# Residual rows copied by ScalarE into the output projection's PSUM bank, in place of two float32 identity products of the last attention round

## The chip, the cores and the metric

The kernel runs on all 8 cores of one Trainium2 chip, as one program with other data on each core. Four cores share one of the two sequences; each owns 128 of its 512 tokens. No core talks to another. The metric is the device time of the slowest core in microseconds (us).

## The reference, cut to what matters

One macaron block on x of 2 x 512 x 512 in float32. The weights `ln_w` scale the rows inside both feed-forward steps, which share all weights.

```
x = x + 0.5 * ffn(layernorm(x))        # inner 1792, SiLU gate
x = x + attention(layernorm(x))        # 32 query heads, 8 key/value heads, 128 wide
x = x + 0.5 * ffn(layernorm(x))

attention: qkv = n @ w_qkv
           p   = softmax(q k' / sqrt(128) - slope * sqrt(distance)), causal
           out = (p v) @ w_o           # w_o is 4096 x 512
```

The middle line is the one that matters here: the x before attention (the residual) is added to a sum over 32 heads of products with `w_o`.

## The kernel before, in words

**Numbers.** Every float32 operand of a product is split into a high part rounded to fp32r and a low part that holds the rest. A product is three fp32r matmuls: high by high, high by low, low by high. ScalarE makes the high parts and VectorE or GpSimd the low parts, for the weights too, which arrive as panels of 128x1024 (512 KB) in a ring of five buffers `raw`. SyncE issues the loads; the load of a panel waits until the low part of the panel five places earlier has been made.

**Stages.** The first feed-forward step is done for all 512 tokens of the sequence (each core repeats it). `add_ffn` on VectorE adds its result to x; `x_added` counts the four token tiles, the core's own (`x_own`) first. The rows are then normalised and turned by TensorE (`turn`, idx 4 to 7), which writes them into PSUM banks; `turn_parts(7)` spreads the last tile over two banks, 7 and 3. ScalarE (`n_high`) and VectorE (`n_low`) take the high and low parts out.

**Attention** goes in rounds `i` from -2 to 7 (`ROUNDS`), one key/value head with its four query heads per round, written out by hand as a software pipeline (lines 1213 to 1248). Round i has, on TensorE in this order: scores of round i + 1; `turn_probs(i, 0)` and `(i, 1)`, which transpose the normalised probabilities; the projection of queries of round i + 2; `turn_probs(i, 2)`; the output projection `project_out(i - 1)`; `weigh_values(i)`, probabilities by values into `o_bank`; then keys and values of round i + 2. The last two rounds have no projections of queries, keys and values left, so pieces of `project_out` are put between the other steps.

**Output projection.** `project_out(g)` adds four heads, three matmuls of 512 columns each, into `y_bank`, which is PSUM bank 7 and stays open from round 1 to the end of attention. It waits for `o_hi_done` ahead of everything and for `o_lo_done` ahead of its first low-part matmul, the third of the call. The very first matmul starts the accumulation (`start=g == 0 and h == 0`).

**Residual.** `add_residual(half)` multiplies 256 columns of `x_own` by the identity matrix in float32 and adds them to `y_bank`. Half 0 is the first thing after the transposes of `turn_probs(7, 1)`; half 1 stands between `project_out(6)` and `project_out(7)`. The profile shows each as two matmul records.

**Last round on the other engines.** ScalarE: `pt_high(7, n)` takes the transposed probabilities of part n out of PSUM (for n = 2 the small copy `pt_last` first), then `o_high(7)`. VectorE: `o_low(6)`, then `pt_low(7, 0)`, `(7, 1)`, `(7, 2)`, then `o_low(7)`. `turn_probs(7, 2)` goes into the PSUM bank that `pt_low(7, 0)` has to leave first. `weigh_values(7)` needs `pt_hi_done` and `pt_lo_done` of each part; its third part (j = 2) is that of `turn_probs(7, 2)`.

**After attention.** `out_done` 8 lets VectorE take the statistics of `y_bank` (`stats(8)` at line 881, recorded at L670); TensorE turns the centred rows and runs the second feed-forward step for the core's own 128 tokens in seven pairs of inner panels (`gate_up2`, `turn_h2`, `down2`). ScalarE there casts the next weights between its SiLUs, in one queue.

Of the kernel before, what the change touches and what calls it, by code (L numbers as in the profile page):

```python
# [16 lines left out]
NB, SEQ, D = 2, 512, 512  # L17
P = 128
KT = D // P
# [7 lines left out]
NG, GH = 8, 4  # L27
# [86 lines left out]
def macaron_program(nc, x_in, w_gu, w_d, ln_w, w_k, w_v, w_q, w_o, dist_in, out):  # L114
    ctx = ExitStack()
    with ctx:
        def sem(name):
            return ctx.enter_context(nc.semaphore(name))
# [6 lines left out]
        def place(name, shape, dt, at=None):  # L125

            size = 4
            for n in shape[1:]:
                size *= n
            where = cursor[0] if at is None else at  # L130
            if at is None:
                cursor[0] += (size + 31) // 32 * 32
                assert cursor[0] <= base + arena_bytes, (name, cursor[0] - base, arena_bytes)
            return nc.alloc_sbuf_tensor_at(name, shape, dt, offset=where)

        ident = place("ident", [P, P], F32)
# [13 lines left out]
        x_own = place("x_own", [P, D], F32)  # L150
# [73 lines left out]
        half = 4 * 2 * P  # L224
# [7 lines left out]
        o_hi = [place(f"o_hi{n}", [P, GH, QT, SHARE], F32R) for n in range(2)]  # L232
        o_lo = [place(f"o_lo{n}", [P, GH, QT, SHARE], F32R) for n in range(2)]
# [5 lines left out]
        bank = [ctx.enter_context(nc.psum_tensor(f"bank{n}", [P, 512], F32)) for n in range(8)]  # L239
        ffn_y, ffn_g, ffn_u = bank[0:4], bank[4:6], bank[6:8]  # L240
        pj_bank, s_bank, pt_bank, o_bank, y_bank = bank[0:2], bank[2:4], bank[4:6], bank[6], bank[7]
# [3 lines left out]
        def turn_parts(idx):  # L245

            if idx == 1:
                return [(bank[1], slice(0, 2)), (bank[7], slice(2, KT))]
            if idx == 2 * QT - 1:
                return [(bank[7], slice(0, 2)), (bank[3], slice(2, KT))]  # L250
            return [(turn_bank[idx], slice(0, KT))]

        def parts_to(idx):
# [8 lines left out]
        def vector_stats(idx):  # L262
# [14 lines left out]
        gu_done, silu_done, h_done, h_hi_done, h_lo_done, down_done, y_done, x_added = (  # L277
            sem(n) for n in ("gu_done", "silu_done", "h_done", "h_hi_done", "h_lo_done", "down_done", "y_done", "x_added"))
# [8 lines left out]
        gu2_done, silu2_done, h2_done, t2_done, h2_hi_done, h2_lo_done, d2_done, result_done = (  # L287
            sem(n) for n in ("gu2_done", "silu2_done", "h2_done", "t2_done", "h2_hi_done", "h2_lo_done", "d2_done",
                             "result_done"))
        pairs_added = sem("pairs_added")  # L290
        table_loaded, warm_set = sem("table_loaded"), sem("warm_set")
        first_high, first_low = sem("first_high"), sem("first_low")
        last_xc_done, last_turned, last_hi_done, last_lo_done, x_kept = (
# [4 lines left out]
        def low_signal(panel):  # L298

            return (low_dve_done if panel in LOW_ON_DVE else low_pool_done), low_count(panel)  # L300

        def out_weights(g):
            n = max(0, g - (NG - 3))
            return wo_hi[n], wo_lo[n]
# [151 lines left out]
        def _(act):  # L456
# [29 lines left out]
            def n_high(idx):  # L486
                a = idx % QT
                for part, (psum, ks) in enumerate(turn_parts(idx)):
                    act.wait_ge(turned, parts_to(idx - 1) + part + 1)
                    src = psum[:, :].rearrange("p (k n) -> p k n", k=KT)[:, ks, :]  # L490
                    if idx < QT:
                        for k in range(ks.start, ks.stop):
                            act.activation(n_hi[:, k, a * P:(a + 1) * P], psum[:, k * P:(k + 1) * P], ACT.Copy,  # L493
                                           scale=lnw_col[:, k:k + 1]).then_inc(n_hi_done, 1)
                    elif a == 0:
                        act.copy(own_hi[:, ks, :], src).then_inc(n_hi_done, 1)
                    else:
                        src = psum[:, :].rearrange("p (k t r) -> p k t r", k=KT, t=QT)[:, ks, :, :]
                        act.copy(by_block(n_hi)[:, ks, :, a, :], src).then_inc(n_hi_done, 1)
# [90 lines left out]
            act.activation(table_warm[:, 1:2], half_power[:, 0:1], ACT.Exp).then_inc(table_loaded, 1)  # L590


            for a in range(QT - 1):
                n_high(QT + a)
            q_copy(0)
# [323 lines left out]
        def _(pe):  # L919
# [16 lines left out]
            def ready(panel):  # L936
                pe.wait_ge(*low_signal(panel))
# [62 lines left out]
            def down(c, a):  # L1000
                rows = slice(a * P, (a + 1) * P)
                d = c // 2 % 2
                return three(ffn_y[a][:, :], h_hi[c % HELD][:, rows], h_lo[c % HELD][:, rows], d_hi[d][:, c % 2, :],
                             d_lo[d][:, c % 2, :], c == 0, c == NC - 1)
# [27 lines left out]
            def project_q(g, between=None, at=KT // 2):  # L1032
                dst = free_bank(("q", g))
                for k in range(KT):
                    if k % 2 == 0:
                        ready(("q", g, k // 2))
                    if k == at and between is not None:
                        between()
                    ins = three(dst[:, :], own_hi[:, k, :], own_lo[:, k, :], wq_hi[:, k, :], wq_lo[:, k, :], k == 0,
                                k == KT - 1)  # L1040
                ins.then_inc(q_done, 1)
# [22 lines left out]
            def score(g, t):  # L1064
                u = QT * g + QT - 1 - t
                w = (t + 1) * P
                if t == QT - 1:
                    pe.wait_ge(k_lo_done, g + 1)
                    pe.wait_ge(q_lo_done, g + 1)
                if u >= 2:  # L1070

                    pe.wait_ge(biased, u - 1)
                dst = s_bank[u % 2][:, 0:w]
                if t == 0:
                    ins = pe.matmul(dst, q_first[:, :], k_first[:, :], start=True, stop=True)
                else:
                    ins = three(dst, q_hi[:, t - 1, :], q_lo[:, t - 1, :], k_hi[:, 0:w], k_lo[:, 0:w], True, True)
                ins.then_inc(s_done, 1)
# [36 lines left out]

            def project_out(g, heads=range(GH)):
                w_hi, w_lo = out_weights(g)
                pe.wait_ge(o_hi_done, g + 1)
                for h in heads:
                    if h % 2 == 0:  # L1120
                        ready(("o", g, h // 2))
                    flat = lambda t: t[:, h, :, :].rearrange("p t r -> p (t r)")
                    pe.matmul(y_bank[:, :], flat(o_hi[g % 2]), w_hi[:, h, :], start=g == 0 and h == 0, stop=False)  # L1123
                    pe.matmul(y_bank[:, :], flat(o_hi[g % 2]), w_lo[:, h, :], start=False, stop=False)  # L1124
                    if h == heads[0]:
                        pe.wait_ge(o_lo_done, g + 1)
                    ins = pe.matmul(y_bank[:, :], flat(o_lo[g % 2]), w_hi[:, h, :], start=False,  # L1127
                                    stop=g == NG - 1 and h == GH - 1)
                if heads[-1] == GH - 1:
                    ins.then_inc(out_done, 1)  # L1130

            def add_residual(half):

                cols = slice(half * D // 2, (half + 1) * D // 2)
                pe.matmul(y_bank[:, cols], ident[:, :], x_own[:, cols], start=False, stop=False)

            def warm_up(n):
                for _ in range(WARM_UP[n]):
# [43 lines left out]
            for c in range(NC):  # L1182
# [3 lines left out]
                for d in [] if c < 2 else [0, 1] if c == 2 else [c - 1] if c <= FIRST_HELD else []:  # L1186
                    down_ready(d)
                    for a in range(QT):
                        ins = down(d, a)
# [10 lines left out]
            for a in range(2, QT):  # L1200
                for c in range(FIRST_HELD, NC):
                    ins = down(c, a)
# [10 lines left out]
            for i in ROUNDS:  # L1213
                if -1 <= i < NG - 1:
                    score(i + 1, 3)
                    score(i + 1, 2)
                if i >= 0:
                    turn_probs(i, 0)
                    turn_probs(i, 1)
                if i == -1:  # L1220
                    project_q(1)
                if -1 <= i < NG - 1:
                    score(i + 1, 1)
                    score(i + 1, 0)
                if 0 <= i < NG - 2:
                    project_q(i + 2, between=lambda: turn_probs(i, 2))
                    if i:
                        project_out(i - 1)
                elif i == NG - 2:
                    project_out(i - 1, range(2))  # L1230
                    turn_probs(i, 2)
                    project_out(i - 1, range(2, GH))
                elif i == NG - 1:
                    add_residual(0)
                    project_out(i - 1, range(1))
                    turn_probs(i, 2)
                    project_out(i - 1, range(1, 2))
                if i >= 0:
                    weigh_values(i)
                if i == NG - 1:  # L1240
                    project_out(i - 1, range(2, GH))
                    add_residual(1)
                if -2 < i < NG - 2:
                    turn_q(i + 2)
                if i + 2 < NG:
                    project_k(i + 2)
                    project_v(i + 2)
# [131 lines left out]
```

## Time and profile before

| what | us |
|---|---|
| median of 3 timed runs | 299.47 (298.78 to 299.55) |
| the profiled execution's own time | 299.93 |
| span of its slowest core, core 5 | 298.2 |
| spans of all cores | 295.7 to 298.2 |
| TensorE busy, core 5 | 292.3 (98%) |
| VectorE, ScalarE, GpSimd busy | 134.9, 162.9, 158.0 |

Stretches of core 5, in us from the start of the span: first feed-forward step to 125.9, turns and first projections to 133.6, attention to 262.5 (the last round from 252.7), norm and second feed-forward step to 296.0, then the output. The profiled execution took 1.7 us more than the span of its slowest core, for what lies around it.

How to read it: the records are of one execution, on one core. Matmul records overlap, since the engine is pipelined; the distance between two starts is what one costs, not its length. PEld is TensorE's weight load, which runs ahead of its matmul. A row in square brackets gives the idle time ahead of an instruction and who ended it.

### The profile page before, as it was taken

To read this page: it belongs to the slowest core of one execution; us is meant where nothing else is said; L and a number is where in the kernel's file an instruction comes from. 1 tells how busy PE (TensorE), PEld (TensorE's weight loads), DVE (VectorE), ACT (ScalarE), POOL (GpSimd) and SP (SyncE) were. 2 spreads that over 40 slices of the span, in tenths; PEclk is the share of its full clock that TensorE was granted. 3 is DMA by queue.
4 is the path that set the end of the run, shared out by engine and by line. 5 is a ranking of instruction groups with operands and counts; after the bars stand their busy time and mean duration, and the time that the engine had idled before them with its cause. 6 is when DMAs were issued, how large, how long until landed. Compare 5 with 4: busy or idle time off the path is not lost.

```text
span 298.2 us, 4123 instructions; the slowest of 8 cores (295.7 to 298.2 us)
## 1 busy us (share of the span) xinstructions
PE 292.3 (98%) x1552; PEld 250.4 (84%) x1552; DVE 134.9 (45%) x283; ACT 162.9 (55%) x320; POOL 158.0 (53%) x89
## 2 busy tenths in 40 slices
PE   8799999999999999999999999999999999999996
PEld 8698888888888888879888888898989898878885
DVE  1856311010111113683446536367535548357663
ACT  1656333134445443245695777747865758577731
POOL 0844905366685853236098098725955274369400
PEclk9999999999999999999999999999999999999999
DMA  5954524223463644002135338460756266248900
GB/s 146 329 195 149 201 74 140 71 85 130 131 179 119 208 141 141 2 0 77 66 112 179 133 91 270 132 214 20 254 150 200 84 149 206 70 142 228 330 7 35
DMA packets 12259, 41.68 MB, mean 140 GB/s; under 512 B 1488, under 2 KB 1744, under 8 KB 12240
## 3 DMA queue, kind: packets, MB, share of 16 engines
q1 hardware_dynamic: 11952, 41.16, 44.2%
q10 hardware_dynamic: 288, 0.26, 0.3%
q8 instruction: 12, 0.20, 0.3%
q14 instruction: 7, 0.06, 0.1%
HBM read 41.16 MB, written 0.26 MB: 139 GB/s over the span
## 4 chain that ended last, share of the span: by engine, by line
PE 94%; DMA 2%; ACT 1%; DVE 1%; issue 0%; POOL 0%; ACTq 0%; POOLq 0%
PE bank L921 24%; PE bank L923 23%; PE bank L922 23%; PE bank L1090 3%; PE bank L1127 2%; PE bank L1123 2%; PE bank L1124 2%; PE bank L978 2%; DMA x_own<-x_dram 2%; PE bank L1105 1%; PE bank L1113 1%; PE bank L1049 1%; PE bank L944 1%; ACT n_hi L493 1%; PE bank L1107 1%; PE bank L929 1%
## 5 line engine op out<-in xcount | busy, mean ns | idle before, releaser
L401 POOL TENSOR_TENSOR gu_lo<-raw,gu_hi 128x1024 fp32r<-128x1024 f32 x18 | 45.1, 2512 | 45.4 <-ACT gu_hi L484 45.4
L401 POOL TENSOR_TENSOR wq_lo<-raw,wq_hi 128x1024 fp32r<-128x1024 f32 x16 | 38.6, 2428 | 37.0 <-ACT wq_hi L484 37.0
L921 PE MATMUL bank<-n_hi,gu_hi 128*128 128x512 f32 (+1 forms) x104 | 39.6, 381 | 0.0
L922 PE MATMUL bank<-n_lo,gu_hi 128*128 128x512 f32 (+1 forms) x104 | 39.6, 381 | 0.0
L923 PE MATMUL bank<-n_hi,gu_lo 128*128 128x512 f32 (+1 forms) x104 | 39.6, 381 | 0.0
L714 DVE TENSOR_TENSOR hf<-bank,silu 128x512 f32<-128x512 f32 x14 | 9.7, 691 | 65.6 <-ACT silu L504 65.6
L504 ACT ACTIVATE silu<-bank 128x512 f32<-128x512 f32 x14 | 8.4, 600 | 47.6 <-PE bank L923 46.7
L921 PE MATMUL bank<-d_hi,h_hi 128*128 128x512 f32 (+1 forms) x72 | 28.2, 392 | 0.0
L923 PE MATMUL bank<-d_hi,h_lo 128*128 128x512 f32 (+1 forms) x72 | 27.7, 384 | 0.0
L922 PE MATMUL bank<-d_lo,h_hi 128*128 128x512 f32 (+1 forms) x72 | 27.6, 384 | 0.0
L484 ACT CAST gu_hi<-raw 128x1024 fp32r<-128x1024 f32 x22 | 22.9, 1056 | 3.3 <-DMA raw<-w_gu_dram 3.3
L923 PEld LDWEIGHTS bank<-n_hi,gu_lo 128*128 128x128 f32 x104 | 19.6, 188 | 3.8
L922 PEld LDWEIGHTS bank<-n_lo,gu_hi 128*128 128x128 f32 x104 | 19.6, 188 | 3.7
L921 PEld LDWEIGHTS bank<-n_hi,gu_hi 128*128 128x128 f32 x104 | 19.6, 188 | 3.7
L541 ACT ACTIVATE scores<-scores,neg_max 128x512 f32<-128x512 f32 (+3 forms) x32 | 17.8, 561 | 6.7 <-DVE neg_max L756 6.7
L756 DVE CUSTOM_DVE_ANT_0 scores<-bank,dist 128x512 f32<-128x512 f32 (+3 forms) x32 | 14.4, 486 | 12.0 <-PE bank L923 12.0
L773 DVE TENSOR_TENSOR pt_lo<-bank,pt_hi 128x512 fp32r<-128x512 f32 (+2 forms) x24 | 13.2, 555 | 13.5 <-ACT pt_hi L550 13.3
L921 PE MATMUL bank<-wv_hi,n_hi 128*128 128x256 f32 x64 | 18.1, 283 | 0.0
L923 PE MATMUL bank<-wv_hi,n_lo 128*128 128x256 f32 x64 | 18.1, 283 | 0.0
L922 PE MATMUL bank<-wv_lo,n_hi 128*128 128x256 f32 x64 | 18.1, 283 | 0.0
L401 POOL TENSOR_TENSOR wo_lo<-raw,wo_hi 128x1024 fp32r<-128x1024 f32 x7 | 16.9, 2410 | 0.0
L484 ACT CAST wq_hi<-raw 128x1024 fp32r<-128x1024 f32 x16 | 16.2, 1067 | 0.0
(188 smaller groups left out, 748.9 us busy)
## 6 DMA issues: line engine op xcount, KB each, us to landing
raw<-w_gu_dram SPq DMA_DIRECT2D x23, 512.0 KB, 4.2
raw<-w_q_dram SPq DMA_DIRECT2D x16, 512.0 KB, 4.2
raw<-w_o_dram SPq DMA_DIRECT2D x16, 512.0 KB, 4.4
raw<-w_d_dram SPq DMA_DIRECT2D x12, 512.0 KB, 4.4
raw<-w_k_dram SPq DMA_DIRECT2D x4, 512.0 KB, 4.3
raw<-w_v_dram SPq DMA_DIRECT2D x4, 512.0 KB, 4.1
raw<-w_gu_dram SPq DMA_DIRECT2D x2, 256.0 KB, 6.7
x_others<-x_dram SPq DMA_DIRECT2D x2, 256.0 KB, 7.7
```

The lines of the kernel that those rows point to most:

```text
L401: pool.tensor_tensor(lo, raw[w % RING][:, :], f(hi), ALU.subtract).then_inc(low_pool_done, 1)
L484: act.copy(panel_parts(panel)[0], raw[w % RING][:, :]).then_inc(high_done, 1)
L504: act.activation(silu[c % 2][:, :], ffn_g[c % 2][:, :], ACT.Silu).then_inc(silu_done, 1)
L541: act.activation(s, s, ACT.Exp, bias=neg_max[:, g % 2, t:t + 1], scale=-1.0, accum_out=row_sum[:, g % 2, t:t + 1]).then_inc(exp_done, 1)
L714: dve.tensor_tensor(hf[c % 2][:, :], ffn_u[c % 2][:, :], silu[c % 2][:, :], ALU.mult).then_inc(h_done, 1)
L756: dve.tensor_tensor_reduce(scores[g % 2][:, SCORE_AT[t]:SCORE_AT[t + 1]], s_bank[u % 2][:, 0:w], dist[:, SEQ - w:SEQ], SCALE * 2.0 ** -g, ...
L773: dve.tensor_tensor(pt_lo[g % 2][:, part], pt_bank[(3 * g + n) % 2][:, 0:PT_AT[n + 1] - PT_AT[n]], f(pt_hi[g % 2][:, part]), ALU.subtract) ...
L921: pe.matmul(dst, w_hi, m_hi, start=first, stop=False)
L922: pe.matmul(dst, w_hi, m_lo, start=False, stop=False)
L923: return pe.matmul(dst, w_lo, m_hi, start=False, stop=last)
L978: pe.matmul((ffn_g, ffn_u)[m][c][:, tokens], weights[0][:, c, m, k, :], rows[:, k, tokens], start=first and k == 0, stop=False)
L1090: ins = pe.transpose(dst[:, at * P:(at + 1) * P], scores[g % 2][:, SCORE_AT[t] + j * P:SCORE_AT[t] + (j + 1) * P], ident[:, :])
```

## The change: what it does

Four edits:

1. ScalarE gets a new instruction behind the table load that follows the first feed-forward step: it waits for `x_added` 1 and copies the 128x512 `x_own` into `y_bank`, raising `y_seeded`.
2. The last turned tile (idx 7) has its first half in bank 2 in place of bank 7, since bank 7 is now occupied from the seed on.
3. `project_out` never starts the accumulation: every matmul adds to what stands in the bank. Its first call waits for `y_seeded`. It also goes by pairs of heads: four high-part matmuls, then two low-part ones, in place of three by three; the wait for `o_lo_done` is now ahead of the fifth matmul.
4. Both `add_residual` calls go, and in round 7 head 1 of `project_out(6)` moves from behind `turn_probs(7, 2)` to ahead of it.

```diff
             if idx == 2 * QT - 1:
-                return [(bank[7], slice(0, 2)), (bank[3], slice(2, KT))]
+                return [(bank[2], slice(0, 2)), (bank[3], slice(2, KT))]
...
+            act.wait_ge(x_added, 1)
+            act.copy(y_bank[:, :], x_own[:, :]).then_inc(y_seeded, 1)
             for a in range(QT - 1):
                 n_high(QT + a)
...
             def project_out(g, heads=range(GH)):
                 w_hi, w_lo = out_weights(g)
+                flat = lambda t, h: t[:, h, :, :].rearrange("p t r -> p (t r)")
+                if g == 0:
+                    pe.wait_ge(y_seeded, 1)
                 pe.wait_ge(o_hi_done, g + 1)
-                for h in heads:
-                    if h % 2 == 0:
-                        ready(("o", g, h // 2))
-                    flat = lambda t: t[:, h, :, :].rearrange("p t r -> p (t r)")
-                    pe.matmul(y_bank[:, :], flat(o_hi[g % 2]), w_hi[:, h, :], start=g == 0 and h == 0, stop=False)
-                    pe.matmul(y_bank[:, :], flat(o_hi[g % 2]), w_lo[:, h, :], start=False, stop=False)
-                    if h == heads[0]:
+                for pair in (heads[n:n + 2] for n in range(0, len(heads), 2)):
+                    ready(("o", g, pair[0] // 2))
+                    for h in pair:
+                        pe.matmul(y_bank[:, :], flat(o_hi[g % 2], h), w_hi[:, h, :], start=False, stop=False, skip_group_check=True)
+                        pe.matmul(y_bank[:, :], flat(o_hi[g % 2], h), w_lo[:, h, :], start=False, stop=False, skip_group_check=True)
+                    if pair[0] == heads[0]:
                         pe.wait_ge(o_lo_done, g + 1)
-                    ins = pe.matmul(y_bank[:, :], flat(o_lo[g % 2]), w_hi[:, h, :], start=False,
-                                    stop=g == NG - 1 and h == GH - 1)
+                    for h in pair:
+                        ins = pe.matmul(y_bank[:, :], flat(o_lo[g % 2], h), w_hi[:, h, :], start=False,
+                                        stop=g == NG - 1 and h == GH - 1, skip_group_check=True)
...
-            def add_residual(half):
-
-                cols = slice(half * D // 2, (half + 1) * D // 2)
-                pe.matmul(y_bank[:, cols], ident[:, :], x_own[:, cols], start=False, stop=False)
...
                 elif i == NG - 1:
-                    add_residual(0)
-                    project_out(i - 1, range(1))
+                    project_out(i - 1, range(2))
                     turn_probs(i, 2)
-                    project_out(i - 1, range(1, 2))
                 if i >= 0:
                     weigh_values(i)
                 if i == NG - 1:
                     project_out(i - 1, range(2, GH))
-                    add_residual(1)
```

## Rows read from the trace of the kernel before

**Rows 1.** The page: the span, and the chain that ended last by engine.
```profile
span 298.2 us, 4123 instructions; the slowest of 8 cores (295.7 to 298.2 us)
...
PE 94%; DMA 2%; ACT 1%; DVE 1%; issue 0%; POOL 0%; ACTq 0%; POOLq 0%
```

**Rows 2.** Waits of TensorE, core 5: who waited for whom, us in total, times, longest.
```profile
PEld bank L1090 <- DVE pt_lo L773: 0.4, 1, 0.4
...
PEld bank L1127 <- DVE o_lo L779: 0.2, 1, 0.2
```

**Rows 3.** Timeline, TensorE, round 7, core 5: start, length, engine, line, operation, operands, count.
```profile
252.68 0.93 PE L1090 MATMUL bank<-ident,scores 128*128 128x128 f32 x7
...
253.44 0.60 PE L1135 MATMUL bank<-x_own,ident 128*128 128x256 f32 x2
...
253.69 0.58 PE L1123 MATMUL bank<-wo_hi_over_n,o_hi 128*128 128x512 f32 x1
...
254.11 0.40 PE L1124 MATMUL bank<-wo_lo_over_n,o_hi 128*128 128x512 f32 x1
...
254.34 0.40 PE L1127 MATMUL bank<-wo_hi_over_n,o_lo 128*128 128x512 f32 x1
...
254.84 0.55 PE L1090 MATMUL bank<-ident,scores 128*128 128x128 f32 x3
...
255.14 0.48 PE L1123 MATMUL bank<-wo_hi_over_n,o_hi 128*128 128x512 f32 x1
...
255.46 0.39 PE L1124 MATMUL bank<-wo_lo_over_n,o_hi 128*128 128x512 f32 x1
...
255.92 0.40 PE L1105 MATMUL bank<-pt_hi,v_hi 128*128 128x512 f32 x1
...
256.16 0.39 PE L1113 MATMUL bank<-pt_lo,v_hi 128*128 128x512 f32 x1
...
257.28 0.36 PE L1113 MATMUL bank<-pt_lo,v_hi 128*128 128x256 f32 x1
```

**Rows 4.** Timeline, TensorE, from the last product of `project_out(6)`, core 5.
```profile
258.88 0.39 PE L1127 MATMUL bank<-wo_hi_over_n,o_lo 128*128 128x512 f32 x1
...
259.11 0.59 PE L1135 MATMUL bank<-x_own,ident 128*128 128x256 f32 x2
...
259.35 0.59 PE L1123 MATMUL bank<-wo_hi_over_q,o_hi 128*128 128x512 f32 x1
...
259.78 0.40 PE L1124 MATMUL bank<-wo_lo_over_q,o_hi 128*128 128x512 f32 x1
```

**Rows 5.** Timeline, ScalarE and VectorE, round 7, core 5.
```profile
254.11 1.15 DVE L773 TENSOR_TENSOR pt_lo<-bank,pt_hi 128x512 fp32r<-128x512 f32 x2
...
255.59 0.38 ACT L550 CAST pt_hi<-bank 128x256 fp32r<-128x256 f32 x1
...
256.00 0.42 DVE L773 TENSOR_TENSOR pt_lo<-bank,pt_hi 128x256 fp32r<-128x256 f32 x1 [0.75 <-ACT pt_hi L550]
...
257.92 0.59 ACT L555 CAST o_hi<-bank 128x512 fp32r<-128x512 f32 x1 [1.95 <-PE bank L1114]
...
258.53 0.69 DVE L779 TENSOR_TENSOR o_lo<-bank,o_hi 128x512 fp32r<-128x512 f32 x1 [2.11 <-ACT o_hi L555]
```

**Rows 6.** Timeline, VectorE and ScalarE, end of the first feed-forward step, core 5.
```profile
122.25 0.69 DVE L721 SCALAR_TENSOR_TENSOR x_own<-bank,x_own 128x512 f32<-128x512 f32 x1 [2.06 <-PE bank L923]
...
126.77 0.59 ACT L496 CAST own_hi<-bank 128x512 fp32r<-128x512 f32 x1 [5.79 <-PE bank L944]
```

**Rows 7.** Timeline, second feed-forward step, core 5: the third pair's h and its transpose.
```profile
275.62 0.48 DVE L897 SCALAR_TENSOR_TENSOR h<-bank,rstd,silu 128x256 f32<-128x256 f32 x1 [1.36 <-ACT silu L658]
...
277.67 0.38 PE L1289 MATMUL bank<-ident,h 128*128 128x128 f32 x2
```

**Rows 8.** Waits of TensorE from 262 us on, core 6.
```profile
PEld bank L1289 <- DVE h L897: 0.3, 1, 0.3
```

**Rows 9.** The page, DMA issues: count, size of one, us from issue to landing.
```profile
raw<-w_gu_dram SPq DMA_DIRECT2D x23, 512.0 KB, 4.2
```

More of the change, by code:

```diff
@@ L289, in macaron_program @@
                              "result_done"))
-        pairs_added = sem("pairs_added")
+        pairs_added, y_seeded = sem("pairs_added"), sem("y_seeded")
         table_loaded, warm_set = sem("table_loaded"), sem("warm_set")
```

## The prediction

> **What bounds the kernel now.** I read the page first, for its chain of waits: 94% of the chain that ended last is TensorE, and the slowest core's span is 298.2 us [rows 1]. So an instruction taken off TensorE is worth its own time, unless a wait takes its place. The question is therefore local: what TensorE does between the last transposes of round 7 and the end of the output projection, and whether what follows can simply start earlier. I read next the list of waits of TensorE. It holds two in this stretch, 0.4 us of `turn_probs(7, 2)` for VectorE's `pt_lo` and 0.2 us of the first low-part matmul for `o_lo` [rows 2]; all eight cores list the same two. Last I read the timelines of the stretch, where the reader is to look at distances between starts.
>
> **Removed: the two float32 products.** The second one is the clean case. Its two records start at 259.11, `project_out(7)` starts at 259.35, but the matmul behind that one comes only at 259.78 [rows 4]. Two ordinary starts of 512 columns are 0.23 apart (258.88 to 259.11, [rows 4]). Without the product, the matmul now at 259.35 stands at 259.11 and the next at 259.34, so the gain is 259.78 - 259.34 = 0.44 us: 0.24 of it before the first fp32r start and 0.20 hidden in the stretched one. The first product shows the same picture: 253.44 to 254.11 is 0.67 [rows 3], of which one matmul is 0.23, so 0.44 too. The bounds for each are 0.24 (only the distance of the starts goes) and 0.59 (the length of its records, [rows 4]); I take 0.44, since it is read from start to start across the product, twice.
>
> The Trainium skill ("TensorE: Matmul & The Clock Gate", Back-to-back issue gap) gives N/2.4 + 2.5 ns for a matmul at full clock; for two records of 256 columns that makes an estimate of 0.22 us per product, near the 0.24 between the starts [rows 4] and half of the 0.44. By that rule the whole sum below would be about 0.2 us smaller. The same skill ("FP8 and Floating Point Precision") counts four passes for true FP32, by which the estimate is 4 x 256/2.4 = 0.43 us; the trace agrees with this one.
>
> **Moved: head 1 of `project_out(6)`, and the first product's place.** Here the old waits come in. Now: product, two matmuls, 0.2 us wait for `o_lo`, one matmul, 0.4 us wait for the bank that `pt_low(7, 0)` leaves, three transposes at 254.84, three matmuls from 255.14, `weigh_values(7)` at 255.92 [rows 2, 3]. After: six matmuls from 253.44. The first fp32r matmul behind transposes takes 0.32 to the next start (255.14 to 255.46, [rows 3]), the other five 0.23 each: 253.44 + 0.32 + 1.15 = 254.91. The wait for `o_lo`, now ahead of the fifth matmul (254.45), is over: that matmul could start at 254.34 before [rows 3]. The wait for `pt_low(7, 0)` is over at 254.84, since VectorE's work does not depend on anything moved (its two records begin at 254.11, [rows 5]). So both waits are filled with head 1's work and the transposes start at 254.91, 0.07 later than now. Three transposes take 0.30 (254.84 to 255.14), so `weigh_values(7)` starts at 255.21. Its first matmul now bears the 0.32 behind transposes: the second is at 255.53, where it is at 256.16 now. The gain so far is 0.63 us. It contains the first product's 0.44; the other 0.19 is what is left of the two waits once the 0.07 and the stretched starts behind the transposes are paid.
>
> **What is late next.** Head 1's three matmuls were also the cover for part 2 of the probabilities, which goes through ScalarE and VectorE. Its high part ends at 255.59 + 0.38 = 255.97 and its low part at 256.00 + 0.42 = 256.42 [rows 5]; with the 0.07 these become 256.04 and 256.49. TensorE wants the low part at L1113's 257.28 - 0.63 = 256.65 [rows 3]. From the end of a VectorE result to the start of the released matmul it is about 0.15 (`o_lo` finished near 254.19 and its matmul started at 254.34). 256.49 + 0.15 = 256.64: the cover is used up to 0.01 us. The high part has 0.45 more. I cost this at 0.00 to 0.10 and take 0.02.
> Ahead of `project_out(7)` the cover also shrinks by the second product. `o_hi` now ends at 257.92 + 0.59 = 258.51 and `o_lo` at 258.53 + 0.69 = 259.22 [rows 5]; 0.63 earlier they are 257.88 and 258.59. The call would start at 259.11 - 0.63 = 258.48, and its fifth matmul, where the wait for `o_lo` now is, at 259.40. 0.6 and 0.8 us are left. Nothing there.
>
> **The pairs.** Two low-part matmuls change places with two high-part ones; the count (96 matmuls of 512 columns) is the same. In rounds 1 to 6 TensorE lists no wait at this place; its only one is of round 7 [rows 2], so a later wait for `o_lo` gives nothing. One more semaphore wait, for `y_seeded`, once, in round 1, when the seed has long been there: 0, or at the most one start of 0.23; I take 0. `skip_group_check` is no instruction.
>
> **The seed.** The copy is of 128x512; the nearest row is ScalarE's 0.59 us for the same shape out of PSUM [rows 6], and double that is my upper bound. `x_added` 1 comes at 122.25 + 0.69 = 122.94, and ScalarE sits idle for 5.79 us before 126.77, waiting for TensorE's turn [rows 6]. Queued behind the waiting copy are only the `n_high` of the tiles, and behind these GpSimd's copies and the projection of queries; the copy is done by 123.6, with 3.1 us to spare. It costs nothing; a copy on the path would cost 0.6. Bank 2 for bank 7 in the last turn: same instructions, its old content was added to x before. 0, with 0.05 on either side.
>
> **The sum.** 0.63 + 0.44 - 0.02 = 1.05 us earlier at the end of `project_out(7)`. What follows on the chain (statistics, centring, turning, second feed-forward step) hangs on that end. The weights for it hang in part on ScalarE's casts behind `o_high(7)`, which move by 0.63, in part on the later chain, which moves by 1.05. On core 5 the third pair's h is ready at 275.62 + 0.48 = 276.10 and is transposed at 277.67 [rows 7], so 1.57 us of slack absorb the 0.42 of difference. So 299.93 - 1.05 = 298.88 for the profiled execution, which lies 0.46 above the median of the timed runs; from the median it is 299.47 - 1.05 = 298.42.
>
> **Rivals.**
> A (0.50), the forecast: 298.4, own range 298.0 to 298.8.
> B (0.13), a new wait in `weigh_values(7)`. The cover is even to 0.01, so any slip of ScalarE or VectorE in part 2 shows. At worst the three matmuls moved away (0.7 us) were all cover; the records allow 0.1 to 0.4. 298.5 to 298.8.
> C (0.07), the float32 switch stays. The 0.20 behind the second product is a cost of something that remains, and only 0.24 goes: 0.63 + 0.24 = 0.87, so 298.60. Against it: rows 3 show the same 0.67 at the other place. This is where the skill's gap rule would put the time.
> D (0.15), the tail gives part of it back. On core 6 TensorE waits 0.3 us for a transpose of h [rows 8], on core 5 it doesn't. With all of it 1.05 earlier and the early loads only 0.63 earlier, one or two such waits (0.3 to 0.6) may appear on the slowest core: 298.7 to 299.0.
> E (0.07), slower: the tail becomes bound by its loads. A cast that waits for its panel holds the SiLU behind it in ScalarE's queue, then h, then the transpose. It decides once the lateness exceeds the 1.57 us of [rows 7]. If the loads of one turn of the ring land one landing time late, 4.2 us [rows 9], it is 4.2 - 1.57 - 1.05 = 1.6 us more than before: 301.0. Against it: no wait of core 5 shows it, and the loads are issued earlier, not later.
> F (0.08), more than counted: waits like that of rows 8 vanish on the slowest core, 0.3 to 0.5: 297.9 to 298.1.
>
> About 0.3% (0.9 us) is what a measurement of this kernel can tell from no change. The forecast lies only 0.15 beyond it, which makes "same" the neighbour of "faster". Faster: nearly all of A (0.46), a third of B (0.04), F (0.08), a bit of C (0.02): 0.60. Slower: E, 0.07. The rest, 0.33, is the same. The range that leaves out 2 in 10 is 297.7 to 299.3: A, B, C, F, and D with the 0.4 by which timed runs lie apart.
>
> **What the changed profile would show.** Right: no float32 product; six matmuls of `project_out(6)` between the seven and the three transposes; `project_out(7)` with all its starts 0.23 apart, the first included; no wait of L1090 for `pt_lo` and none of L1127 for `o_lo`; from the first of the seven transposes (252.68) to VectorE's statistics 1.05 us less; a ScalarE copy of 0.6 some 3 us ahead of the cast of `own_hi`; an unchanged distance from the statistics to the end. B shows as a wait of L1113 or L1105 for `pt_lo` or `pt_hi`; C as a stretched start in `project_out(7)` that stays; D and E as waits of L1289 for h, with ScalarE waiting for a panel before. The forecast is wrong if the stretch shrinks by under 0.8 us, or if the tail grows by more than 0.3.

## The result and the profile after

The changed kernel takes 298.38 us (median of 20 runs, 297.66 to 299.97) against 299.48 us of the kernel before (median of 20, 298.78 to 301.52). The ratio is 0.9963, with a 95% interval of 0.9952 to 0.9974: 1.1 us faster, a small gain, but clear of the noise. The forecast was 298.4.

The page of the changed kernel, slowest core (core 0), answers to [rows 1]:

```profile
span 296.6 us, 4116 instructions; the slowest of 8 cores (295.6 to 296.6 us)
...
PE 291.5 (98%) x1548; PEld 249.4 (84%) x1548; DVE 140.5 (47%) x283; ACT 163.0 (55%) x321; POOL 158.7 (54%) x89
...
PE 87%; DMA 6%; POOL 4%; ACT 1%; DVE 1%; SPq 1%; issue 0%; ACTq 0%
```

TensorE has four matmul records fewer (1552 before), ScalarE one instruction more (321 against 320). The chain of this core is 87% TensorE, where [rows 1] had 94%; the rest goes through a late weight panel in the tail (see "The tail" below). The spans of the two slowest cores differ by 1.6 us, but that is no measure of the change: core 5 of the kernel before was 1.04 us later than core 0 of the changed one already at the end of the first feed-forward step (122.25 against 121.21). So I compare stretches inside each core. Marks that both kernels have: VectorE's first `x_own` sum (end of the first feed-forward step), TensorE's seven transposes of round 7, VectorE's statistics after attention, and the last sum into `x_own`. Median of the eight cores, in us, each distance from start to start:

| stretch | before | after |
|---|---|---|
| `x_own` to the seven transposes | 130.40 | 130.40 |
| seven transposes to the three | 2.16 | 2.37 |
| seven transposes to the statistics | 9.83 | 8.82 |
| statistics to the last sum | 33.09 | 33.06 |

All of the gain, 1.01 us, lies in the third line, and all eight cores show it (9.82 to 9.83 before, 8.77 to 8.82 after). The two long distances agree to 0.03. This is far sharper than the whole time, whose interval is 0.7 us wide, and the experiments below are read by it.

Timeline of the changed kernel, core 0, TensorE with ScalarE and VectorE, round 7; it answers to [rows 3, 5]:

```profile
251.62 0.93 PE L1092 MATMUL bank<-ident,scores 128*128 128x128 f32 x7
...
252.43 0.69 DVE L781 TENSOR_TENSOR o_lo<-bank,o_hi 128x512 fp32r<-128x512 f32 x1 [1.13 <-ACT o_hi L555]
252.45 0.53 PE L1127 MATMUL bank<-wo_hi_over_n,o_hi 128*128 128x512 f32 x1
252.81 0.40 PE L1128 MATMUL bank<-wo_lo_over_n,o_hi 128*128 128x512 f32 x1
...
253.52 0.63 PE L1132 MATMUL bank<-wo_hi_over_n,o_lo 128*128 128x512 f32 x2
...
253.99 0.49 PE L1092 MATMUL bank<-ident,scores 128*128 128x128 f32 x3
254.23 0.48 PE L1107 MATMUL bank<-pt_hi,v_hi 128*128 128x512 f32 x1
...
254.55 0.39 PE L1115 MATMUL bank<-pt_lo,v_hi 128*128 128x512 f32 x1
...
255.09 0.42 DVE L775 TENSOR_TENSOR pt_lo<-bank,pt_hi 128x256 fp32r<-128x256 f32 x1 [0.90 <-ACT pt_hi L550]
...
255.70 0.36 PE L1115 MATMUL bank<-pt_lo,v_hi 128*128 128x256 f32 x1
...
257.51 0.39 PE L1127 MATMUL bank<-wo_hi_over_q,o_hi 128*128 128x512 f32 x1
257.74 0.39 PE L1128 MATMUL bank<-wo_lo_over_q,o_hi 128*128 128x512 f32 x1
```

The reader is to see that the three transposes come later than before (2.37 behind the seven, not 2.16), although the products are gone; that they cost only 0.24 to the next start, not 0.30; and that `project_out(7)` opens with a plain start of 0.23 (257.51 to 257.74) where [rows 4] had 0.43. The two waits of [rows 2] are gone from TensorE's list.

The seed, ScalarE, core 5 of the changed kernel; it answers to [rows 6]:

```profile
121.43 0.59 ACT L594 COPY bank<-x_own 128x512 f32<-128x512 f32 x1 [2.00 <-DVE x_own L723]
125.23 0.59 ACT L496 CAST own_hi<-bank 128x512 fp32r<-128x512 f32 x1 [3.21 <-PE bank L946]
```

0.59 us, with 3.21 us of idle behind it.

### The profile page after: what moved, and what is told of

The parts are those of the page before. It is cut to its first block, busy times and chain, and to the rows that moved or that the text cites. A ratio compares the mean times of both kernels' runs of the same rounds, so it can differ in the third digit from the quotient of the medians.

```text
span 296.6 us, 4116 instructions; the slowest of 8 cores (295.6 to 296.6 us)
## 1 busy us (share of the span) xinstructions
PE 291.5 (98%) x1548; PEld 249.4 (84%) x1548; DVE 140.5 (47%) x283; ACT 163.0 (55%) x321; POOL 158.7 (54%) x89
## 4 chain that ended last, share of the span: by engine, by line
PE 87%; DMA 6%; POOL 4%; ACT 1%; DVE 1%; SPq 1%; issue 0%; ACTq 0%
PE bank L923 22%; PE bank L924 22%; PE bank L925 22%; POOL gu_lo L401 3%; DMA raw<-w_gu_dram 3%; PE bank L1092 3%; PE bank L1127 3%; DMA raw<-w_d_dram 2%; PE bank L1128 2%; PE bank L1132 2%; PE bank L1107 1%; PE bank L1115 1%; PE bank L1051 1%; PE bank L946 1%; PE bank L980 1%; PE bank L1109 1%
## 5 line engine op out<-in xcount | busy, mean ns | idle before, releaser
L401 POOL TENSOR_TENSOR gu_lo<-raw,gu_hi 128x1024 fp32r<-128x1024 f32 x18 | 46.1, 2565 | 43.6 <-ACT gu_hi L484 43.6
L770 DVE TENSOR_SCALAR scores<-scores,row_inv 128x512 f32<-128x512 f32 (+3 forms) x32 | 19.3, 661 | 0.4
```

What stands on the lines that cost most here:

```text
L401: pool.tensor_tensor(lo, raw[w % RING][:, :], f(hi), ALU.subtract).then_inc(low_pool_done, 1)
L770: dve.tensor_scalar(s, s, row_inv[:, g % 2, t:t + 1], None, ALU.mult).then_inc(probs_ready, 1)
```

## The experiments

The two theories at stake: that the parts of the change depend on each other, since what is taken away ahead of a wait is swallowed by the wait; or that the products are simply worth their own time. And beside it, what one float32 product costs, and whether the seed costs anything. "Stretch" is the distance from the seven transposes to the statistics; all values are medians over the cores. Ratios are to the kernel before, on the same chip.

### seed_only: the products go, the order stays

```diff
-                    add_residual(0)
                     project_out(i - 1, range(1))
                     turn_probs(i, 2)
                     project_out(i - 1, range(1, 2))
...
-                    add_residual(1)
```

These lines are against the kernel before. The seed, the moved bank and the missing accumulation start are as in the changed kernel; the heads go one by one, as before.

> The seed replaces both float32 products, but the order of the output projection stays that of before: head by head, and head 1 of project_out(6) behind turn_probs(7, 2). Theory (the two waits swallow what is freed in front of them): the first product stood ahead of a wait for o_lo and a wait for the bank that pt_low(7, 0) leaves, which ends at a time that VectorE sets. Removing it only lengthens these waits, so the three transposes start where they start in the kernel before; only the second product's 0.44 us is gained. Distance from the seven transposes to the statistics: 9.83 - 0.44 = 9.39 us, the kernel 0.44 us faster than before, and TensorE lists a wait of 0.8 to 1.0 us in all ahead of L1127's counterpart and of the transposes. Rival (the products are worth their own time, and the new order adds the small rest): 2 x 0.44 = 0.88 us faster, 8.95 us.

Stretch 9.36, which is 0.47 less than before; ratio 0.9987 (0.9972 to 1.0002). Timeline of TensorE, core 1:

```profile
251.95 0.93 PE L1092 MATMUL bank<-ident,scores 128*128 128x128 f32 x7
252.79 0.53 PE L1127 MATMUL bank<-wo_hi_over_n,o_hi 128*128 128x512 f32 x1
253.15 0.41 PE L1128 MATMUL bank<-wo_lo_over_n,o_hi 128*128 128x512 f32 x1
253.52 0.50 PE L1131 MATMUL bank<-wo_hi_over_n,o_lo 128*128 128x512 f32 x1
254.12 0.55 PE L1092 MATMUL bank<-ident,scores 128*128 128x128 f32 x3
...
255.19 0.40 PE L1107 MATMUL bank<-pt_hi,v_hi 128*128 128x512 f32 x1
```

The three transposes are 2.17 behind the seven and `weigh_values(7)` 3.24, where [rows 3] have 2.16 and 3.24 (254.84 - 252.68 and 255.92 - 252.68). The first product's removal bought nothing at all. The second matmul behind the seven comes 0.23 earlier than before (1.20 behind them, not 1.43), but the third only 0.09 (1.57, not 1.66) and the transposes not at all. The waits of the same core, 0.2 and 0.4 in [rows 2], are now

```profile
PEld bank L1131 <- DVE o_lo L781: 0.4, 1, 0.4
PEld bank L1092 <- DVE pt_lo L775: 0.4, 1, 0.4
```

The wait for `pt_lo` still ends when VectorE has left the bank. The rival (8.95) falls.

### order_only: the new order, the products kept

```diff
                 elif i == NG - 1:
+                    add_residual(0)
                     project_out(i - 1, range(2))
                     turn_probs(i, 2)
...
                     project_out(i - 1, range(2, GH))
+                    add_residual(1)
```

as an edit of the changed kernel, which also loses the seed, has the last turned tile in bank 7 again and starts the accumulation by its first matmul.

> The new order of the changed kernel (pairs of heads, head 1 moved ahead of turn_probs(7, 2)), with both float32 products kept at their old places and no seed. Theory: head 1 fills the waits, so the distance from the seven transposes to the statistics falls by 0.2 to 0.3 us, from 9.83 to 9.55 to 9.65. Together with the 0.44 of the seed alone this is 0.64 to 0.74, less than the 1.01 us of the whole change: the two parts need each other. Rival (the parts add up): if the seed alone gives 0.88, the order gives 0.13 (9.70); if the order alone gives nothing, 9.83.

Stretch 9.51, 0.32 less than before; ratio 0.9987 (0.9975 to 0.9998). Timeline of TensorE, core 1:

```profile
251.16 0.93 PE L1090 MATMUL bank<-ident,scores 128*128 128x128 f32 x7
251.93 0.60 PE L1136 MATMUL bank<-x_own,ident 128*128 128x256 f32 x2
252.17 0.58 PE L1123 MATMUL bank<-wo_hi_over_n,o_hi 128*128 128x512 f32 x1
252.59 0.39 PE L1124 MATMUL bank<-wo_lo_over_n,o_hi 128*128 128x512 f32 x1
...
253.75 0.49 PE L1090 MATMUL bank<-ident,scores 128*128 128x128 f32 x3
```

No wait is left in the stretch. Most of the 0.32 is the wait for the bank: in [rows 3] the transposes start 0.50 behind the matmul before them (254.34 to 254.84), here a plain 0.23, so 0.27. The transposes, no longer started out of a wait, give another 0.06. The four kernels close as a sum: 0.47 by the seed alone and 0.32 by the order alone make 0.79, and the whole change gives 1.01. The missing 0.22 is the first product. In the old order it is worth 0; in the new one, where nothing waits behind it, it is worth 2.59 - 2.37 = 0.22, the difference of the transposes' place with it and without it. The second product is worth 0.47 in either. 0.32 + 0.22 + 0.47 = 1.01. The gain of the order came 0.02 above my 0.2 to 0.3.

### unpaired: the pairs undone, head 1 still moved

```diff
-                for pair in (heads[n:n + 2] for n in range(0, len(heads), 2)):
-                    ready(("o", g, pair[0] // 2))
+                for pair in (heads[n:n + 1] for n in range(len(heads))):
+                    if pair[0] % 2 == 0:
+                        ready(("o", g, pair[0] // 2))
```

> The changed kernel, with head 1 still ahead of turn_probs(7, 2), but each head's three matmuls together again, so that the wait for o_lo stands ahead of the third matmul of the call. Theory: in the changed kernel the third matmul would start 1.43 us after the seven transposes' start, and o_lo can release it at 1.65; everything behind shifts by 0.2 us, and the distance to the statistics goes from 8.82 to 9.0, time 0.2 us over the changed kernel. Rival (the pairs do nothing, their wait is filled either way, since the three transposes wait for pt_low(7, 0) later on): 8.82.

Stretch 9.05, 0.23 more than the changed kernel; ratio 0.9971 (0.9957 to 0.9984). The rival (8.82) falls. The three transposes are at 2.61. Waits and timeline of TensorE, core 1:

```profile
PEld bank L1133 <- DVE o_lo L781: 0.4, 1, 0.4
```

```profile
252.26 0.41 PE L1129 MATMUL bank<-wo_lo_over_n,o_hi 128*128 128x512 f32 x1
252.63 0.51 PE L1133 MATMUL bank<-wo_hi_over_n,o_lo 128*128 128x512 f32 x1
252.98 0.40 PE L1128 MATMUL bank<-wo_hi_over_n,o_hi 128*128 128x512 f32 x1
```

The wait for `o_lo` is back ahead of the third matmul, which comes 0.37 behind the second and is followed after 0.35, where plain starts are 0.23 apart. So the pairs alone carry 0.23 of the 1.01, by standing two matmuls that wait for nothing in front of the wait.

### one_product and four_products: the price of a float32 product

```diff
                     project_out(i - 1, range(2, GH))
+                    for _ in range(1):          # four_products: range(4)
+                        add_residual(1)
```

> The changed kernel with one float32 identity product of 256 columns put back between project_out(6) and project_out(7); its right half then has the residual twice, so the output is not the reference's. Theory (a float32 product takes the time of four passes over its 256 columns, and the next matmul's start is stretched by half of it): the distance from the seven transposes to the statistics goes from 8.82 to 9.26, +0.44. Rival (only the distance between the starts belongs to the product, the stretch to the switch of operand type that transposes cause too): +0.24 to 0.33, 9.06 to 9.15.

> The changed kernel with four float32 identity products of 256 columns in a row between project_out(6) and project_out(7); the right half then has the residual five times, so the output is not the reference's. Theory (each has its own 0.44 us): the distance from the seven transposes to the statistics goes from 8.82 to 10.57, +1.75, with starts of the products 0.43 apart. Rival (a product costs its two starts, 0.22 to 0.25, and the switch back to fp32r costs 0.2 once): +1.1 to 1.2, 9.9 to 10.0. Here the skill's gap rule and its four passes stand apart by 0.8 us in the sum.

Stretch 9.29 and 10.56: +0.47 for one, +1.74 for four. The three further ones cost (1.74 - 0.47)/3 = 0.42 each. Ratios 0.9986 (0.9974 to 0.9998) and 1.0031 (1.0011 to 1.0051). Timeline of TensorE, four_products, core 1:

```profile
257.38 0.63 PE L1132 MATMUL bank<-wo_hi_over_n,o_lo 128*128 128x512 f32 x2
257.85 1.89 PE L1140 MATMUL bank<-x_own,ident 128*128 128x256 f32 x8
259.39 0.58 PE L1127 MATMUL bank<-wo_hi_over_q,o_hi 128*128 128x512 f32 x1
259.81 0.40 PE L1128 MATMUL bank<-wo_lo_over_q,o_hi 128*128 128x512 f32 x1
```

From the first product to the matmul behind them it is 1.54, which can be read as three times 0.43 and once 0.25; the last product's other part shows as the stretch of the next start (0.42 in place of 0.23). So the distance from a float32 matmul to the fp32r one behind it shows only about half of its price. TensorE, one_product, core 1:

```profile
257.40 0.59 PE L1140 MATMUL bank<-x_own,ident 128*128 128x256 f32 x2
257.65 0.58 PE L1127 MATMUL bank<-wo_hi_over_q,o_hi 128*128 128x512 f32 x1
258.06 0.39 PE L1128 MATMUL bank<-wo_lo_over_q,o_hi 128*128 128x512 f32 x1
```

By the same reading a product alone is 0.25 and 0.18 (0.41 less 0.23), together 0.43; the rest of its 0.47 lies in the eleven starts that follow, which on core 1 take 2.54 with the product ahead (one_product) and 2.49 without it (the changed kernel). Why they do was not found. The rival is out: 9.9 to 10.0 was its value for four.

The Trainium skill ("FP8 and Floating Point Precision", TensorE Precision Notes) counts four passes for true FP32; over 256 columns that is an estimate of 0.43 us, and the runs agree, with 0.42. By the gap formula of the Trainium skill ("TensorE: Matmul & The Clock Gate", Back-to-back issue gap) the estimate is 0.22 us; for these operands the runs do not agree, and the measurement decides.

### seed_x4 and seed_x8: the seed's cover

```diff
-            act.copy(y_bank[:, :], x_own[:, :]).then_inc(y_seeded, 1)
+            for n in range(4):                  # seed_x8: range(8)
+                if n:
+                    act.wait_ge(y_seeded, n)
+                act.copy(y_bank[:, :], x_own[:, :]).then_inc(y_seeded, 1)
```

TensorE waits for the last of them.

> The changed kernel with the seed's copy made four times in a row, each waiting for the one before. Theory (the seed lies in an idle stretch of ScalarE with 3.1 us to spare): four copies of 0.6 and some 0.1 for each wait are 2.8 us, still ended by the time of the first turned tile; no change of the time, and the distance from VectorE's x_own to the seven transposes stays 130.4. Rival (the seed has a cost already, by its place in ScalarE's queue or in PSUM): each further copy adds, 0.5 us or more in all.

> The same with eight copies. Theory: 5.6 us, which end 1.8 us behind the time at which ScalarE now starts the cast of own_hi, so everything behind is late by 1.0 to 1.8 us: the distance from VectorE's x_own to the seven transposes goes from 130.4 to 131.4 to 132.2, and the time by as much. If eight copies cost nothing either, the projection of queries doesn't hang on that cast and the slack is larger than I read.

Four copies change nothing: 130.39 from `x_own` to the seven transposes, stretch 8.82, ratio 0.9977 (0.9954 to 1.0001). The seed is free, and the rival by which it had a cost already falls. Eight copies make the first distance 130.68, 0.28 more; ratio 0.9979 (0.9960 to 0.9998). That is well under my 1.0 to 1.8. ScalarE of seed_x8, core 1:

```profile
121.13 4.96 ACT L597 COPY bank<-x_own 128x512 f32<-128x512 f32 x8 [1.99 <-DVE x_own L726]
126.02 0.58 ACT L496 CAST own_hi<-bank 128x512 fp32r<-128x512 f32 x1
```

The eight copies take 4.96 us, not 5.6: the waits between them cost nearly nothing. The cast behind them, which comes 1.09 us late (126.02 is 5.62 behind that core's `x_own`; in the changed kernel's core 1 it is 4.53), has cover of its own too: behind the turn that feeds it, TensorE has nine matmuls of the feed-forward step and the turn of the next tile to do before it wants the low part made from that cast. Only there TensorE has a wait that the changed kernel's core 1 does not list:

```profile
PEld bank L926 <- DVE own_lo L700: 0.2, 1, 0.2
```

I had read the idle time of ScalarE as the whole slack, and it is only the first part of it.

### after_again: the changed kernel once more

> The changed kernel itself, beside the others of this call on the same chip: 0.2 to 0.5% faster than before, and on every core 8.8 us from the seven transposes to the statistics, 130.4 from x_own to the seven transposes, 33.1 from the statistics to the last sum. A rival by which the gain comes from the tail or from the start would show in one of the other two distances.

Ratio 0.9969 (0.9946 to 0.9993); 130.41, 8.81 and 33.09 us. The gain is in the one stretch, and neither the start nor the typical tail has a part in it. One core had a tail of 34.52 (see "The tail").

## Why the prediction came out right, and where its steps missed

**The bound, the place and the seed.** Right. TensorE is what the time hangs on, the seed is 0.59 us in a pause of ScalarE (seed_x4), and nothing changed ahead of round 7.

**The waits are filled by head 1 and the pairs.** Right in kind, and seed_only and unpaired show it: without the moved head the first product's time turns into waiting, and without the pairs 0.23 comes back. One reading was wrong. The wait for `o_lo` cost TensorE's matmuls nothing in the kernel before. These are the rows of `o_lo`, and of the weight load and the matmul that use it, core 5:

```profile
253.50 0.69 DVE L779 TENSOR_TENSOR o_lo<-bank,o_hi 128x512 fp32r<-128x512 f32 x1 [1.13 <-ACT o_hi L555]
254.24 0.19 PEld L1127 LDWEIGHTS bank<-wo_hi_over_n,o_lo 128*128 128x128 f32 x1 [0.17 <-DVE o_lo L779]
254.34 0.40 PE L1127 MATMUL bank<-wo_hi_over_n,o_lo 128*128 128x512 f32 x1
```

It was the weight load that sat idle; the matmul at 254.34 stands a plain 0.23 behind the one at 254.11. Only the wait for the bank cost time. The wait for `o_lo` would have begun to cost once the product ahead was gone, and the pairs keep it from doing so.

**The size of the first part, 0.63.** This term was too large: read at the same mark (the second matmul of `weigh_values(7)`), it is 3.48 before (256.16 - 252.68, [rows 3]) and 2.93 after (254.55 - 251.62), so 0.55. Four readings in it were off. I let the fp32r matmuls begin 0.76 behind the seven transposes, since the float32 product did; an fp32r matmul begins 0.83 behind them. I took 0.32 to the next start from a place behind three transposes; behind seven it is 0.36. I took 1.15 for the five starts behind that; they take 1.18 (252.81 to 253.99). And I took 0.30 for the three transposes from a place where they came out of a wait; without one they take 0.24. The first three made the transposes 0.21 later than before in place of the predicted 0.07; the last gave 0.06 of it back. The statement that the 0.63 contained the first product's 0.44 was wrong as well: behind transposes the product was worth 0.22 (order_only against the changed kernel), since part of the switch to fp32r remains without it. The rival by which such a cost stays (C) was therefore half right at this place, and wrong at the other.

**The second product, 0.44.** Measured 0.47; the 0.03 is not in the two starts that I read but in the ones behind them.

**What is late next.** Right that it costs nothing, but for a partly wrong reason. My 0.15 from the end of a VectorE result to a released start came from the matmul at 254.34, which was not held up by `o_lo`, as said above. Where a start is really released, the distance is 0.05 to 0.06: in seed_only `o_lo` ends at 252.77 + 0.69 = 253.46 and its matmul starts at 253.52, in unpaired 251.89 + 0.69 = 252.58 and 252.63.

```profile
252.77 0.69 DVE L781 TENSOR_TENSOR o_lo<-bank,o_hi 128x512 fp32r<-128x512 f32 x1 [1.14 <-ACT o_hi L555]
```

In the changed kernel the low part of part 2 ends at 255.09 + 0.42 = 255.51 and its matmul starts at 255.70, in its unchanged place 0.14 behind the one before; so about 0.13 us is left, not the 0.01 of the prediction. The prediction's term of 0.02 and the weight of rival B rested on that. No wait is listed, so rival B did not come.

**The sum.** 0.55 + 0.47 = 1.02 against 0.63 + 0.44 - 0.02 = 1.05. Errors of opposite sign, 0.08 one way, 0.03 and 0.02 the other, make the sum look better than its terms. That the time itself came out within 0.04 us of the forecast is luck beyond that: its interval is 0.7 us wide.

**The tail.** 33.06 against 33.09: it moved as a block. The waits of which rival D spoke exist and are no effect of the change. In the profiled execution of the changed kernel it was core 0, the slowest, that had one:

```profile
PEld bank L1286 <- DVE h L899: 0.6, 1, 0.6
```

Its tail is 33.62, the other seven are at 33.04 to 33.10. In the kernel before it was cores 1 and 6 (33.37 and 33.30), in others none to three of the eight, and once, in after_again, core 7 with 34.52, some 1.4 over the others, which is more than the whole gain. It strikes one core or another in each execution and is part of the spread of the times.

The chain of core 0 shows where it comes from (start, length, what):

```profile
274.45 7.38 DMA raw<-w_d_dram
...
281.91 1.06 ACT d_hi L484
...
282.99 1.23 DVE d_lo L709
284.22 0.41 DVE h L899
...
284.67 0.44 PE bank L1286 x2
```

A weight panel takes 7.38 us to come in, and ScalarE's cast waits for it. The SiLU stands behind the cast in ScalarE's queue, h behind the panel's low part in VectorE's, and TensorE's transpose behind h. On core 7 of after_again the same chain starts with a load of 8.21 us; on core 6 of the kernel before, a cast waited 2.52 us for its panel ahead of the wait in [rows 8]. This is the mechanism that the prediction kept for rival E. It is there in both kernels, as waits of 0.3 to 1.5 us on single cores: on 2 of 8 cores before, on 3 of 16 in the two profiled executions of the changed kernel. What rival E claimed, that the change brings it on and makes the kernel slower, was not seen.

**Left open.** Why one panel or another comes in late was not studied. Why a switch between transposes or float32 products and fp32r matmuls stretches a start was not studied either; the runs show only what it costs. A further step was not tried: with statistics of the left columns while TensorE still adds the right ones, which would need the halves in two banks, part of VectorE's 0.7 us might be hidden. No run shows it.

## What to carry to other kernels

Before pricing an instruction that is to go, look for the next wait behind it: taken away alone it may be worth nothing (here 0 of 0.22), and what pays is the removal together with work moved into the wait. Price it from the same neighbours, from a start well ahead of it to one well behind it, since a float32 matmul shows nearly half of its cost in the start behind the next one. A listed wait is a cost only where the matmul behind it comes later than its plain distance: compare the starts of the matmuls, not the idle time of the weight load. An addition to an accumulating bank can be made its starting value, by an engine that is idle at that time. The Trainium skill ("PSUM — Partial Sum Buffer", The four PSUM rules) says that such a value is added to only where an earlier matmul has left its mark, and is overwritten elsewhere. The changed kernel agrees with the first case: `x_own` is in its output, though no product adds it. No run here shows the second case.

## What the runs showed that I had not expected

An fp32r matmul starts 0.83 to 0.84 us behind the first of seven transposes where a float32 one starts at 0.76 to 0.77, and three transposes take 0.24 to the next start in a stream but 0.30 out of a wait. Eight ScalarE copies chained by semaphores ran at 0.62 us each, 0.03 over the length of one. And idle time of an engine ahead of a step is not the step's slack: ScalarE's 3.2 us behind the seed held 4.4 us of further copies (8 copies, 4.96 us, less the first) for 0.28 us of delay.
